# An adaptive-norm block with a routed FFN: residual sum of the mixer in TensorE's bank, ranks ahead of the logits, and the table of tiles in parts

## The diff under test

- The residual sum: TensorE first writes `xs` into bank 3 by an identity product, then adds the mixer's output to it by identity products in place of transposes. VectorE takes the second norm's statistics from the bank, and ScalarE copies the sum back to `xs`; VectorE's add goes.
- TensorE counts the ranks ahead of the logits instead of behind them.
- The table of tiles is computed in three parts behind the clamps of jobs 1, 2 and 3, laid out by TensorE in job 4 (bank 1 instead of 6) and read in job 5. The comparison of all 96 tiles with all experts (`tile_is`) goes; `select` compares with each tile's expert instead, in one instruction for each tile.

```diff
                                    bank[4][:, :].rearrange("p (q d) -> p q d", q=TPB), ACT.Copy).then_inc(row_ok, 1)
                 if batch(s):
+                    act.wait_ge(gated_ps, s + 1)
+                    act.wait_ge(stat2_ok, s + 1)
+                    act.activation(rows_of(s), bank[3][:, :].rearrange("p (q d) -> p q d", q=TPB), ACT.Copy)\
+                       .then_inc(x2_ok, 1)
...
                     act.wait_ge(norm2_ok, s + 1)
+                    act.wait_ge(x2_ok, s + 1)
...
                     dve.wait_ge(gated_ps, s + 1)
-                    then(dve.tensor_tensor(rows_of(s), rows_of(s), bank[3][:, :].rearrange("p (q d) -> p q d", q=TPB),
-                                           ALU.add))
                     for q in range(TPB):
-                        ins = dve.bn_stats(stats2[:, q, :], xs[:, TPB * s + q, :])
+                        ins = dve.bn_stats(stats2[:, q, :], bank[3][:, q * D:(q + 1) * D])
                     ins.then_inc(stat2_ok, 1)
...
+            def tile_starts():
+
+                then(dve.tensor_tensor(count_f[:, :], next_row[:, :], first_row[:, :], ALU.subtract))
...
+            def tile_steps():
...
+            def tile_columns():
...
             def tile_table():
                 dve.wait_ge(te_ps, 1)
-                dve.tensor_copy(table[0:1, 0, :], bank[6][0:1, 0:P]).then_inc(route_ok, 1)
-                dve.tensor_copy(table[0:1, 1, :], bank[6][0:1, P:2 * P]).then_inc(route_ok, 1)
-                dve.tensor_scalar(bar[:, :], bank[6][:, 2 * P:2 * P + RT], part_f[:, :], NOWHERE, ALU.is_le, ALU.mult)\
+                dve.tensor_copy(table[0:1, 0, :], bank[1][0:1, 0:P]).then_inc(route_ok, 1)
+                dve.tensor_copy(table[0:1, 1, :], bank[1][0:1, P:2 * P]).then_inc(route_ok, 1)
+                dve.tensor_scalar(bar[:, :], bank[1][:, 2 * P:2 * P + RT], part_f[:, :], NOWHERE, ALU.is_le, ALU.mult)\
                    .then_inc(route_ok, 1)
-                dve.tensor_tensor(tile_is,
-                                  bank[6][:, 3 * P:3 * P + RT].rearrange("p (t a) -> p t a", a=1).to_broadcast([P, RT, E]),
-                                  iota16[:, 0:E].rearrange("p (a e) -> p a e", a=1).to_broadcast([P, RT, E]),
-                                  ALU.is_equal).then_inc(tile_is_ok, 1)
+                dve.tensor_copy(tile_expert[:, :], bank[1][:, 3 * P:3 * P + RT]).then_inc(te_read, 1)
 
...
-                then(dve.tensor_tensor(chosen[:, :, :, :], rows_meta[:, u:u + G, :, :],
-                                       tile_is[:, t:t + G, :].rearrange("p g (a e) -> p g a e", a=1)
-                                       .to_broadcast([P, G, 2, E]), ALU.mult))
+                for g in range(G):
+                    ins = dve.scalar_tensor_tensor(chosen[:, g, :, :],
+                                                   iota16[:, 0:E].rearrange("p (a e) -> p a e", a=1)
+                                                   .to_broadcast([P, 2, E]), tile_expert[:, t + g:t + g + 1],
+                                                   rows_meta[:, u + g, :, :], ALU.is_equal, ALU.mult)
+                then(ins)
                 dve.tensor_reduce(sel[:, u:u + G, :], chosen[:, :, :, :], AX.X, ALU.add).then_inc(sel_ok, 1)
...
-                if j == 1:
-                    tile_table()
-                    dve.wait_ge(tile_is_ok, 1)
...
+                if j == 1:
+                    tile_starts()
+                if j == 2:
+                    tile_steps()
+                if j == 3:
+                    tile_columns()
+                if j == 5:
+                    tile_table()
+                    dve.wait_ge(te_read, 1)
...
+                    at_least(pe, var2_ok, s)
+                    at_least(pe, x2_ok, s)
+                    pe.wait_ge(ld_x[s * XL // B], 16)
+                    pe.matmul(bank[3][:, :].rearrange("p (q d) -> p q d", q=TPB), ident[:, :], rows_of(s),
+                              start=True, stop=False)
...
+                if chosen_at(s) is not None:
+                    rank(chosen_at(s))
                 if batch(s - 1):
                     b = s - 1
                     pe.wait_ge(h2T_ok, b + 1)
...
-                if chosen_at(s) is not None:
-                    rank(chosen_at(s))
                 if batch(s):
                     pe.wait_ge(gatedT_ok, s + 1)
-                    at_least(pe, var2_ok, s)
                     for q in range(TPB):
                         for c in range(C):
-                            ins = pe.transpose(bank[3][:, q * D + c * P:q * D + (c + 1) * P],
-                                               gatedT[:, c, q * P:(q + 1) * P], ident[:, :])
+                            ins = pe.matmul(bank[3][:, q * D + c * P:q * D + (c + 1) * P],
+                                            gatedT[:, c, q * P:(q + 1) * P], ident[:, :], start=False,
+                                            stop=(q == TPB - 1 and c == C - 1))
                     ins.then_inc(gated_ps, 1)
...
+                if r == 1:
+                    pe.wait_ge(te_read, 1)
...
-                    pe.wait_ge(tile_is_ok, 1)
+                    pe.wait_ge(logit_ok, B)
                     pe.wait_ge(slots_ok, len(GROUPS))
...
-                if j == 0:
+                if j == 4:
                     pe.wait_ge(te_ok, 1)
-                    pe.matmul(bank[6][0:1, 0:P], te_col[:, 0:1], ident[:, :], start=True, stop=True)
-                    pe.matmul(bank[6][0:1, P:2 * P], te_col[:, 1:2], ident[:, :], start=True, stop=True)
-                    pe.matmul(bank[6][:, 2 * P:3 * P], te_col[:, 2:3].to_broadcast([P, P]), ident[:, :],
+                    pe.matmul(bank[1][0:1, 0:P], te_col[:, 0:1], ident[:, :], start=True, stop=True)
+                    pe.matmul(bank[1][0:1, P:2 * P], te_col[:, 1:2], ident[:, :], start=True, stop=True)
+                    pe.matmul(bank[1][:, 2 * P:3 * P], te_col[:, 2:3].to_broadcast([P, P]), ident[:, :],
                               start=True, stop=True)
-                    pe.matmul(bank[6][:, 3 * P:4 * P], te_col[:, 0:1].to_broadcast([P, P]), ident[:, :],
+                    pe.matmul(bank[1][:, 3 * P:4 * P], te_col[:, 0:1].to_broadcast([P, P]), ident[:, :],
                               start=True, stop=True).then_inc(te_ps, 1)
                 if 0 <= j - 2 < JOBS:
                     down(j - 2)

```

More of the change, by code:

```diff
@@ L157, in adaln_block @@
         bar = sb("bar", [P, RT], fp32)
+        tile_expert = sb("tile_expert", [P, RT], fp32)
         stage_a = wmod_s[:, :, :, :].rearrange("p a c n -> p (a c n)")
         xT = stage_a[:, 0:4 * D].rearrange("p (u g c t) -> p u g c t", u=2, g=G, c=C)
-        tile_is = stage_a[:, 4 * D:4 * D + RT * E // 2].bitcast(fp16).rearrange("p (t e) -> p t e", e=E)
         clip = wa_T[:, :, :, :].rearrange("p u g n -> p u (g n)").rearrange("p u (g n) -> p u g n", g=G)
@@ L205, in adaln_block @@
                              "slots_ok", "meta_ok"))
+        x2_ok = sem("x2_ok")
         sent, ends_ok, zeroed, zero_stored = (sem(n) for n in ("sent", "ends_ok", "zeroed", "zero_stored"))
         filled = [sem(f"filled{h}") for h in range(E // FILLS)]
-        te_ok, te_ps, route_ok, tile_is_ok = (sem(n) for n in ("te_ok", "te_ps", "route_ok", "tile_is_ok"))
+        te_ok, te_ps, route_ok, te_read = (sem(n) for n in ("te_ok", "te_ps", "route_ok", "te_read"))
         xrow_ld = [sem(f"xrow_ld{n}") for n in range(XR)]
@@ L734, in _ @@
             dve.tensor_copy(fill_at[:, :], next_row[0:1, :]).then_inc(ends_ok, 1)
[L735 to L760, removed]
+            def tile_starts():
+                then(dve.tensor_tensor(count_f[:, :], next_row[:, :], first_row[:, :], ALU.subtract))
+                then(dve.tensor_scalar(tiles_i[:, :], count_f[:, :], float(P - 1), None, ALU.add))
+                then(dve.tensor_scalar(tiles_i[:, :], tiles_i[:, :], 7, None, ALU.logical_shift_right))
+                then(dve.tensor_scalar(tiles_f[:, :], tiles_i[:, :], 1.0, None, ALU.max))
+                then(dve.tensor_tensor_scan(last_tile[:, :], one_t[:, :].to_broadcast([P, E]), tiles_f[:, :], 0.0,
+                                            ALU.mult, ALU.add))
+                then(dve.tensor_tensor(first_tile[:, :], last_tile[:, :], tiles_f[:, :], ALU.subtract))
@@ new lines, in tile_steps @@
+            def tile_steps():
+                then(dve.scalar_tensor_tensor(steps_u[:, 0, :], first_row[:, :], 1.0 / P, first_tile[:, :],
+                                              ALU.mult, ALU.subtract))
+                then(dve.scalar_tensor_tensor(steps_u[:, 1, :], first_tile[:, :], float(P), count_f[:, :],
+                                              ALU.mult, ALU.add))
+                then(dve.tensor_copy(cols_u[:, :, 0:1], steps_u[:, :, 0:1]))
+                then(dve.tensor_tensor(cols_u[:, :, 1:E], steps_u[:, :, 1:E], steps_u[:, :, 0:E - 1], ALU.subtract))
@@ new lines, in tile_columns @@
+            def tile_columns():
```

(11 more changed lines are left out.)

## The computation

```python
def step(state, seg_t):                       # the mixer, d = sigmoid(decay)
    state = d * state + (1.0 - d) * seg_t
...
h = _layernorm(x, axis=-1) * (1 + ca) + sa
x = x + ga * _L0_attn_ref(h, L0_attn_W_in, L0_attn_W_out, L0_attn_decay, L0_attn_bias)
h = _layernorm(x, axis=-1) * (1 + cb) + sb
...
logits = flat @ router_w.T
scores = jnp.sqrt(jax.nn.softplus(logits))
_, idx = jax.lax.top_k(scores + expert_bias, K)
topv = jnp.take_along_axis(scores, idx, axis=1)
topv = topv / (topv.sum(axis=-1, keepdims=True) + 1e-20)
...                                           # _clamped_swiglu:
g = jnp.clip(x @ wg.T, -ALPHA, ALPHA)
u = jnp.clip(x @ wu.T, -ALPHA, ALPHA)
return jax.nn.silu(g) * u @ wd.T
...
x = x + gb * (sum over the chosen experts, weighted by topv, + the shared expert)
```

## The kernel as it stood

| | before |
|---|---|
| median of 3 runs | 334.55 us |
| the profiled execution | 333.89 us, span 332.1 us |
| busy | PE 274.3 us (83%), DVE 202.7 (61%), ACT 166.2 (50%), POOL 165.7 (50%) |
| load of a tile of rows (`packed<-sent_dram`) | x96, 2.3 us from issue to landing |

### One profiled run, no edit

How to read it: one execution, slowest core, us unless ns; L and a number is a source line. 1 busy time by engine, 2 the same in 40 slices (tenths; PEclk the granted TensorE clock), 3 DMA queues, 4 the chain that set the end, 5 groups by cost and what they waited for, 6 DMA issues and landing times.

```text
span 332.1 us, 5726 instructions
## 1 busy us (share of the span) xinstructions
PE 274.3 (83%) x1428; PEld 231.0 (70%) x1428; DVE 202.7 (61%) x663; ACT 166.2 (50%) x436; POOL 165.7 (50%) x187
## 2 busy tenths in 40 slices
PE   1988777869745689999999999999999999940684
PEld 1976666657633478888888888888888888820233
DVE  3269867796668753468886655554555655520787
ACT  3248876875643034455556655656565555640000
POOL 5000177777777750017677665656656565672000
PEclk9999978997755599999999999999999999995599
DMA  6805567888898897767455564555556441004998
GB/s 243 289 0 203 198 228 258 300 304 281 279 363 311 274 322 226 209 201 236 149 161 154 173 187 141 181 157 173 151 173 187 153 141 57 3 1 136 416 409 303
DMA packets 31519, 69.18 MB, mean 208 GB/s; under 512 B 6474, under 2 KB 23020, under 8 KB 29824
## 3 DMA queue, kind: packets, MB, share of 16 engines
q1 hardware_dynamic: 23248, 48.29, 44.8%
q0 software_dynamic: 7808, 18.95, 15.6%
q10 hardware_dynamic: 432, 1.58, 1.2%
HBM read 47.64 MB, written 30.58 MB: 236 GB/s over the span
## 4 chain that ended last, share of the span: by engine, by line
PE 70%; DVE 11%; DMA 8%; ACT 6%; issue 3%; SPq 1%; POOLq 0%; POOL 0%; ACTq 0%
PE bank L1012 28%; PE bank L1037 15%; PE bank L988 6%; PE bank L925 5%; DMA w<-expert_out_dram 5%; PE bank L1023 4%; PE bank L864 3%; ACT mix_room L490 2%; PE bank L871 2%; PE bank L943 2%; DMA wmod_s<-in_wmod_a_dram 2%; PE bank L917 2%; DVE wmod_s L768 1%; SPq L331 1%; PE bank L953 1%
## 5 line engine op out<-in xcount | busy, mean ns | idle before, releaser
L377 POOL DMA_INDIRECT expert_out_dram<-mix_room,goes x96 | 99.1, 1032 | 80.1 <-ACT mix_room L523 55.2
L1012 PE MATMUL bank<-w,wmod_s 128*128 x384 | 91.3, 381 | 0.2
L368 POOL DMA_INDIRECT sent_dram<-packed,slot_of x64 | 62.1, 970 | 54.3 <-DVE slot_of L685 35.4
L1012 PEld LDWEIGHTS bank<-w,wmod_s 128*128 128x128 f32 x384 | 69.2, 190 | 8.7 <-issue 1.2
L1037 PE MATMUL bank<-w,mix_room 128*128 (+1 forms) x224 | 57.7, 380 | 1.1 <-ACT mix_room L509 1.1
L509 ACT ACTIVATE mix_room<-bank 128x256 f32<-128x256 f32 x56 | 21.5, 384 | 72.4 <-PE bank L1023 72.4
L780 DVE TENSOR_TENSOR mix_room<-mix_room,wa_T 128x256 f32<-128x256 f32 x56 | 24.6, 439 | 52.4 <-ACT mix_room L505 52.4
L1037 PEld LDWEIGHTS bank<-w,mix_room 128*128 128x128 f32 x224 | 42.4, 190 | 7.3 <-issue 1.6
L775 DVE TENSOR_SCALAR wa_T<-bank 128x512 f32<-128x512 f32 x56 | 38.5, 688 | 13.5 <-PE bank L1012 13.4
L523 ACT ACTIVATE mix_room<-bank,sel 128x256 f32<-128x256 f32 x96 | 40.2, 476 | 0.6 <-PE bank L1037 0.6
L505 ACT ACTIVATE mix_room<-wa_T 128x256 f32<-128x256 f32 x56 | 22.9, 410 | 18.2 <-DVE wa_T L775 18.1
(11 more groups left out here) (163 smaller groups left out, 368.1 us busy)
## 6 DMA issues: line engine op xcount, KB each, us to landing
packed<-sent_dram SPq DMA_DIRECT2D x96, 160.0 KB, 2.3
w<-in_experts_t_dram SPq DMA_DIRECT2D x8, 1536.0 KB, 7.5
w<-expert_out_dram SPq DMA_DIRECT2D x7, 1024.0 KB, 11.1
sent_dram<-zero_rows_dram SPq DMA_DIRECT2D x32, 160.0 KB, 3.5
xs<-in_x_dram SPq DMA_DIRECT2D x4, 512.0 KB, 11.2
expert_out_dram<-mix_room,goes POOLq DMA_INDIRECT x96, 2.5
out_dram<-w SPq DMA_DIRECT2D x6, 256.0 KB, 8.4
sent_dram<-packed,slot_of POOLq DMA_INDIRECT x64
```

What stands on the lines that cost most here:

```text
L368: pool.indirect_dma_start(sent_dram, bass.IndirectOffsetOnAxis(ap=slot_of[:, t, k:k + 1], axis=0), packed[:, t, :], None).then_inc(sent, 16)
L377: pool.indirect_dma_start(y_dram, bass.IndirectOffsetOnAxis(ap=goes[:, t % YR:t % YR + 1], axis=0), yo[:, t % YR, :], None, bounds_check=T ...
L1012: ins = pe.matmul(bank[2 + j % 2][:, g * D:(g + 1) * D], x_T[:, c, :], w[:, c, :], start=(c == 0), stop=(c == C - 1))
```

## Expected

TensorE, almost always busy in the routed stage, was taken as the bound, so the end moves with the first routed transposes: 1.5 + 2.2 = 3.7 us, less about 1, is 2.7 us off 334.55; 331.8 us predicted, range 328.5 to 335.

## On the chip

Slower: a run takes 2.8% more time than it did.

The changed kernel took 344.15 us (343.65 to 347.32, 4 runs) against 335.18 us for the kernel before beside it: a ratio of 1.028, with a 95% interval of 1.0205 to 1.0356. It is slower; the forecast was 331.8 us. The profiled executions took 343.9 us (span 342.1) and 333.89 us (span 332.1). Some executions of a kernel are slower than the others whatever was changed; medians here are of all runs and ratios of the fast ones alone, so a ratio need not be that of the two medians.

The account below looks back on a forecast made before the run.

Parts of the forecast that it names:

- 0.25 to 0.3 us less for each: Mixer steps: earlier ranks and the dropped add, less the identity product and copy, gain this in each of eight steps.
- the unlikely one: Mixer: product and copy lengthen each step 0.4 us, fills come 3 us later, idle costs 1 us; 337 us, slower chance 0.1.
- the add that went: Mixer step, VectorE: the residual add of 0.68 us goes, counted as a gain in each step.
- The earlier ranks: Mixer step: slots wait 2.10 us for ranks behind the logits; ranks ahead of them cut part of it.
- 2.5 us of earlier fills: GpSimd's scatters ahead of the row loads: they allow about 2.5 us of gain before they rule instead of the fills.
- the forecast's 2.2 us: Mixer: total gain over eight steps at 0.25 to 0.3 us each, moving the fills ahead of the row loads.
- my estimate of 0.5 to 0.9: Mixer step, TensorE: cost in us of the added identity product, set against the gains.
- The copy hides nothing under the aggregation: Mixer step, ScalarE: the copy was forecast at 0.58 us, partly under the aggregation.
- the slack: First routed transposes: at 131.60 us with rows there at about 130.1; moving the table gains only these 1.5 us.
- forecast: about 1 us: Ahead of the routed stage: TensorE waits some 5 us for rows, its granted clock may fall, costing about 1 us.

## Review

### Why the prediction was wrong

**The main cause.** Forming the residual sum in TensorE's bank made each step of the mixer longer, where I had forecast 0.25 to 0.3 us less for each. In steps at full clock the step went from 8.94 to 10.50 us: 1.08 us on TensorE and 0.48 us on ScalarE. From the second norm of the first batch to that of the last it took 74.99 us in place of 68.97, so the slots came later, and with them the last scatter (7.4 us), the 24 fills (6.5 us) and the row loads behind both (6.5 us). With the residual sum alone put back as it was, the mixer took 69.13 us and the kernel 338.48 us, 1.0048 times before (0.9969 to 1.0127), against 1.028 for the whole change. I had named this way as the unlikely one, with steps 0.4 us longer and 337 us; they were 0.86 us longer each on average.

**The step that failed.** I took the path of a step to run through VectorE: slots that wait for ranks, then the add, then the statistics. I had read that in one step, where it is so (ScalarE waited 1.37 us for the variances), and carried it to all. In five of the seven steps before, the path runs from TensorE's row transposes to ScalarE's copy of them and from there to the norm, since ScalarE takes its work in order; in the step from 33.91 us on VectorE's variances were ready at 41.29 us, before that copy began at 41.40. So the add that went was worth nothing in those steps, and after the change VectorE's result lies ready for 1.1 us. In the other two ScalarE waited 0.53 and 1.37 us for VectorE, and no more than that could be gained in them. The earlier ranks did cut VectorE's wait for them, from 2.0 to 2.25 us in five batches to 1.1 to 1.5 in four, but with them, and with the residual sum put back, the mixer took 69.13 us, as before. The same mixer took 66.07 and 68.97 us in two profiles, so a small gain of theirs is neither shown nor excluded.

**The limit that I had too wide.** I had reckoned that GpSimd's scatters would allow 2.5 us of earlier fills. Before, the last scatter landed at about 126.2 us (an estimate), 0.8 us ahead of the end of the fills, and the scatters follow each other every 1.27 us from 40.54 us on, so shorter steps behind the first slots cannot bring them forward. In the kernel that got only the new select the fills came 0.8 us earlier than before and the loads 1.7 us later, held by the last scatter. So of the forecast's 2.2 us only what the steps ahead of the first slots give, and 0.8 us more, could have reached the row loads.

**What was mis-sized.** The identity product costs 0.86 us, within my estimate of 0.5 to 0.9, but on the path nearly in full: from the projection's end to the products that add the mixer's output TensorE took 1.88 us in place of 1.10. I didn't count that the products that add the mixer's output take 0.97 us where transposes took 0.66. The copy hides nothing under the aggregation, which had ended 1.1 us before ScalarE came; it adds 0.48 us. With the identity product alone moved into TensorE's idle time ahead of the norm, the mixer took 68.44 us and the loads started at 127.24 us, as early as before; with the copy alone moved behind the norm they started at 130.16 us in place of 134.32. The two savings, 7.1 and 4.2 us, are together more than the 6.5 us that were lost, so they don't add: in part each comes from fewer projections at half clock (up to 3.05 us in place of 1.73), which lengthened two of the changed kernel's seven steps to 12.2 us. At full clock the product's move took 0.58 us off a step and the copy's 0.54.

On the product's price, the Trainium skill, "FP8 and Floating Point Precision", section "TensorE Precision Notes", says that true fp32 takes four passes through the array. The trace agrees with that as a price: 0.86 us for 512 columns at a granted clock of 1.00 (2.4 GHz) is 4.0 clocks for each column.

**The clock before.** The kernel before had slow projections in four of the seven steps: 3.15 us in place of 1.74 in the step from 42.85 us on, with a granted clock of 0.78 from 45 to 60 us. The changed kernel had them in two, with 1.00 in that window, and that gave part of the loss back: at full-clock prices seven steps would have cost 7 x 1.56 = 10.9 us, and they cost 6.0. Why the clock held better is not shown.

**What held.** Taking the table of tiles out from between the shared jobs does bring TensorE to the routed transposes ahead of the rows, and the slack was what I had said: the loads came 6.5 us later and the transposes 5.15, so 1.4 us were gained (forecast 1.5). But that gain was spent. TensorE waits 4.19 us for the rows and then runs its first job slowly, 1.74 us more to the next one (forecast: about 1 us). With the identity product moved ahead of the norm the wait was 5.38 us, the clock 0.53 to 0.62 after it and the loss 2.8 us; with eleven more products in the wait the clock stayed at 1.00 and the distance was 3.25 us again. The Trainium skill, "TensorE: Matmul & The Clock Gate", section "Loop structure matters more than you think", warns of long waits for DMA between matmuls, behind which TensorE runs cold; these two runs agree, with a single wait.

**What I left out.** The select in two instructions takes VectorE 0.48 us in place of 0.28 in each routed job. I had passed over it, as VectorE is busy for only 59% of the routed stage (73.70 of 125 us). In the six or seven jobs that also add the shared expert's output VectorE is nearly always at work (from 161.21 to 164.97 us of the changed kernel it idles once, 0.48 us, for ScalarE), and there the longer select cost 1.70 us; alone in the kernel before it lengthened these jobs by 1.84 us.

**The sum.** Of the 10.0 us between the spans, 5.15 are the later rows less the slack, 1.74 the clock after the wait, 1.70 the select. The last 1.41 lie behind the last weight products for a gate, where the loads of the experts' outputs took 18.31 us in place of 17.03; the change touches nothing there, and in the profiles of six variants of the two kernels that stretch took 43 to 45 us (43.1 before, 44.5 after). I leave that part open. Whether the earlier ranks and the parted table alone, with the old select, would gain anything was not run.

### What to carry to other kernels

Before counting an operation that goes as a gain, look in several steps, at either clock, at which engine's in-order queue the next stage really waits in; here a 0.68 us add was hidden behind another engine's copy in five steps of seven, and the work that replaced it was not. If work is moved to the engine on the path, put it into that engine's wait: the same product, moved from behind the projection to ahead of the norm, left each full-clock step 0.58 us shorter. Look for the second chain, too: when the rows waited for both the fills and the scatters, a gain on the fills alone was worth at most the 0.8 us between them. And an average load of 59% says nothing of the few jobs in which extra work makes an engine the slowest.

### What was unexpected of the hardware

- An fp32 product of 128 x 512 is recorded as two instructions of 0.43 us at full clock, 0.86 us in all. Four fp32 transposes of 128 x 128 took 0.66 us, and the accumulating products that replaced them 0.97 to 1.16.
- A wait of 5.38 us on TensorE cost 2.8 us in the job behind it (granted clock 0.53 to 0.62), one of 4.19 us cost 1.74.
- GpSimd's scatters start every 1.27 us (0.97 us each and 0.30 between). In the kernel before, 64 of them ran from 40.54 to 122.29 us with one longer break, of 0.78 us, and the last landed about 0.8 us ahead of the end of the fills (an estimate).
- The same mixer took 68.97 us in one profile and 66.07 in another, with slow projections in four and in two of the seven steps.
